# Loading the first weights of a quantised feed-forward during the attention stage before it

**Profiler page.** How to read it: one execution, slowest core, us unless ns; L and a number is a source line. 1 busy time by engine, 2 the same in 40 slices (tenths; PEclk the granted TensorE clock), 3 DMA queues, 4 the chain that set the end, 5 groups by cost and what they waited for, 6 DMA issues and landing times. The chain is left out here.

```text
span 3401.8 us, 54336 instructions
## 1 busy us (share of the span) xinstructions
PE 3014.5 (89%) x17744; PEld 2189.0 (64%) x17844; DVE 2115.3 (62%) x4069; ACT 1739.4 (51%) x4719; POOL 1559.0 (46%) x1101
## 2 busy tenths in 40 slices
PE   7997999999999993777799898898997899869999
PEld 6775555555556551333677777787776777757777
DVE  5444777777777763887577767767675666542221
ACT  4444666766667664454445444445443777631111
POOL 2222555555555550111477777677786444400000
PEclk9998999999999997899899999999998999979999
DMA  2111000000000003111422322322322211131000
GB/s 87 38 61 41 7 25 12 25 12 25 12 14 23 12 13 130 40 46 41 149 78 87 137 72 88 127 86 86 111 87 84 82 52 52 38 138 37 37 25 13
DMA packets 76091, 198.33 MB, mean 58 GB/s; under 512 B 5792, under 2 KB 7328, under 8 KB 72736
## 3 DMA queue, kind: packets, MB, share of 16 engines
q1 hardware_dynamic: 75936, 196.27, 16.9%
HBM read 162.56 MB, written 33.69 MB: 58 GB/s over the span
## 5 line engine op out<-in xcount | busy, mean ns | idle before, releaser
L1689 POOL TENSOR_TENSOR sb_terms<-sb_terms 128x1040 f32<-128x1040 f32 (+2 forms) x160 | 615.8, 3849 | 249.7 <-DVE sb_terms L1772 242.1
L815 POOL TENSOR_TENSOR ma_probs<-ma_probs,ma_rsum 128x512 f32<-128x512 f32 x512 | 523.8, 1042 | 401.4 <-DVE ma_rsum L835 399.4
L829 DVE TENSOR_REDUCE ma_negmax<-ma_scores 128x1 f32<-128x512 f32 x512 | 342.9, 675 | 136.5 <-PE ma_scores L1024 136.1
L925 ACT ACTIVATE ma_probs<-ma_scores,ma_negmax 128x512 f32<-128x512 f32 x512 | 360.1, 703 | 47.6 <-DVE ma_negmax L829 47.5
L1772 DVE TENSOR_SCALAR sb_terms<-sb_idx,sb_table 128x520 f32<-128x520 int32 x512 | 352.9, 760 | 42.7 <-DMA sb_idx<-in_tm_indices 42.7
L1034 PE MATMUL ma_work<-ma_ident,ma_probs 128*128 128x128 f32 x2048 | 270.9, 276 | 23.1 <-POOL ma_probs L815 16.3
L1034 PEld LDWEIGHTS ma_work<-ma_ident,ma_probs 128*128 128x128 f32 x2048 | 233.6, 141 | 81.5 <-ACT ma_probsT L954 39.2
L1968 PE MATMUL sb_ring<-sb_xnT_high,sb_w_high 128*128 128x512 f32 x512 | 211.5, 413 | 36.2 <-DVE sb_w_low L1729 34.7
L1045 PE MATMUL ma_obank<-ma_probsT,ma_v 128*64 128x512 f32 x1024 | 233.8, 598 | 1.5 <-DVE ma_oT_low L854 1.5
L1968 PE MATMUL sb_ring<-sb_xnT_high,sb_w_low 128*128 128x512 f32 x512 | 206.7, 404 | 0.0
L1968 PE MATMUL sb_ring<-sb_xnT_low,sb_w_high 128*128 128x512 f32 x512 | 206.6, 403 | 0.0
(11 more groups left out here) (378 smaller groups left out, 7708.2 us busy)
## 6 DMA issues: line engine op xcount, KB each, us to landing
sb_w_raw<-in_sb_packs SPq DMA_DIRECT2D x66, 768.0 KB, 4.7
sb_wv_raw<-in_sb_w_quads SPq DMA_DIRECT2D x16, 1024.0 KB, 6.5
sb_idx<-in_tm_indices SPq DMA_DIRECT2D x32, 260.0 KB, 5.1
looked_up<-sb_found SPq DMA_DIRECT2D x32, 260.0 KB, 5.1
tm_row_low<-looked_up SPq DMA_DIRECT2D x5, 1040.0 KB, 12.1
sa_x<-in_x SPq DMA_DIRECT2D x4, 1024.0 KB, 9.4
sa_xres<-in_x SPq DMA_DIRECT2D x4, 1024.0 KB, 7.5
stream<-sa_y SPq DMA_DIRECT2D x4, 1024.0 KB, 5.1
```

The lines of the kernel that those rows point to most:

```text
L815: pool.tensor_tensor(probs[:, r, :], probs[:, r, :], rsum[:, r:r + 1].broadcast_to([P, D]), ALU.mult).then_inc(probs_ready, 1)
L829: dve.tensor_reduce(negmax[:, u % KEPT:u % KEPT + 1], scores[u % RING][:, :], AX.X, ALU.max, negate=True).then_inc(negmax_ready, 1)
L925: act.activation(probs[:, r, :], scores[u % RING][:, :], ACT.Exp, bias=negmax[:, r:r + 1], accum_out=sums[:, r:r + 1]).then_inc(exps_ready, 1)
L1689: pool.tensor_tensor(out, left, right, ALU.add).then_inc(sums_made, 1)
```

**Timings so far.**

| | us |
|---|---|
| median of 3 runs (3399.01 to 3401.53) | 3400.06 |
| the profiled execution's own time | 3403.49 |
| its span | 3401.8 |
| TensorE busy | 3014.5 (89%) |
| VectorE busy | 2115.3 (62%) |
| ScalarE busy | 1739.4 (51%) |
| GpSimd busy | 1559.0 (46%) |

**Computes.**

```python
x = x + _L0_xattn_ref(_layernorm(x), ctx_2048, W_q, W_kv, W_out, b_out)   # along the model axis
x = x + _L0_ffn_ref(_layernorm(x), w1, b1, w2, b2)

def _weight_quant(w):
    scale = jnp.clip(jnp.mean(jnp.abs(w)), EPS_W)
    return jnp.clip(jnp.round(w / scale), -1, 1) * scale
def _bitlinear(x, w, b):
    xq = _activation_quant(_layer_norm(x))
    return jnp.einsum('bsd,fd->bsf', xq, _weight_quant(w)) + b
h = jax.nn.gelu(_bitlinear(x, w1, b1), approximate=False)     # w1: 2048 x 512
return _bitlinear(h, w2, b2)                                  # w2: 512 x 2048
```

**Patch.** The buffer of w1 and its semaphore move out of the feed-forward into a holder that is opened before the attention and closed after the feed-forward; closing it clears its semaphore and runs one more barrier of all engines. The load of w1 is issued by the attention's queue in its last batch, behind the load of that batch's residual and ahead of its last store. The feed-forward no longer issues it; ScalarE waits on the same semaphore as before. The attention's own buffers now lie beside the held one.

```diff
-def model_axis_attention(nc, x_in, ctx, wq, wkv, w_out, b_out, x_out):
+def model_axis_attention(nc, x_in, ctx, wq, wkv, w_out, b_out, x_out, next_w, next_w_t, next_w_in):
...
             over_batches(sp, batch)
+            sp.dma_start(next_w[:, :, :], next_w_t.rearrange("(k p) n -> p k n", p=P)).then_inc(next_w_in, 16)
             store(BATCHES - 1)
             sp.wait_ge(stored, 16 * BATCHES + 16)
...
-def bit_mlp(nc, x_in, w1_t, b1, w2_t, b2, x_out):
+def bit_mlp(nc, x_in, w1f, w1_in, b1, w2_t, b2, x_out):
...
-        w1f = st.sb("w1f", [P, KD, F])
...
             sp.dma_start(x[:, :], x_in[0]).then_inc(x_in_s, 16)
-            sp.dma_start(w1f[:, :, :], w1_t.rearrange("(k p) n -> p k n", p=P)).then_inc(w1_in, 16)
             sp.dma_start(w2f[:, :, :], w2_t.rearrange("(k p) n -> p k n", p=P)).then_inc(w2_in, 16)
...
+    run(0)
+    with Stage(nc, "carried") as held:
+        a["bm_w1_tile"], a["bm_w1_in"] = held.sb("bm_w1", [P, KD, 4 * D]), held.sem("bm_w1_in")
+        run(1)
+        run(2)
+    for n in range(3, len(STAGES)):
+        run(n)
```

More of the change, by code:

```diff
@@ L1165, in bit_mlp @@
         y_bank = st.bank("y_b")
-        w1_in, w2_in, b_in, x_in_s, xres_in, stored = (st.sem(s) for s in ("w1_in", "w2_in", "b_in", "x_in", "xres_in", "stored"))
+        w2_in, b_in, x_in_s, xres_in, stored = (st.sem(s) for s in ("w2_in", "b_in", "x_in", "xres_in", "stored"))
         consts, made = st.sem("consts"), st.sem("made")
@@ L2339 @@
                                         a["sa_w_proj_t"][:, 2 * D:3 * D], a["sa_w_out_t"], 32 ** -0.5, True),
-    lambda nc, a, x, y: model_axis_attention(nc, x, a["ctx"], a["ma_wq"], a["ma_wkv"], a["ma_w_out"], a["ma_b_out"], y),
-    lambda nc, a, x, y: bit_mlp(nc, x, a["bm_w1_t"], a["bm_b1"], a["bm_w2_t"], a["bm_b2"], y),
+    lambda nc, a, x, y: model_axis_attention(nc, x, a["ctx"], a["ma_wq"], a["ma_wkv"], a["ma_w_out"], a["ma_b_out"], y,
+                                             a["bm_w1_tile"], a["bm_w1_t"], a["bm_w1_in"]),
+    lambda nc, a, x, y: bit_mlp(nc, x, a["bm_w1_tile"], a["bm_w1_in"], a["bm_b1"], a["bm_w2_t"], a["bm_b2"], y),
     lambda nc, a, x, y: self_attention_128(nc, x, a["sb_packs"], a["sb_w_quads"], a["sb_b_heads"], a["sb_b_out"], y,
@@ L2352, in build, with run @@
     a = dict(a, looked_up=nc.dram_tensor("looked_up", [SLICES, P, SLICE], F32, kind="Internal").ap())
[L2353 to L2358, removed]
+    streams = [a["x"]] + [nc.dram_tensor(f"stream{n}", [BATCHES, P, D], F32, kind="Internal").ap()
+                          for n in range(len(STAGES) - 1)] + [out]
+    def run(n):
+        STAGES[n](nc, a, streams[n], streams[n + 1])
+    run(0)
[5 more added lines that the diff above has]
+        run(n)
 def kernel(**inputs):
```

**Forecast.** The prediction took the kernel, where the change acts, as bound by a transfer, the load of w1. Its terms, 3400.1 - 13.0 + 1.0, gave 3388.1 us; it predicted 3388 us, between 3383 and 3394 us.

**Outcome.** About level: a run takes 0.35% less time than it did.

| | before | after |
|---|---|---|
| median of 7 runs each, us | 3400.85 (3399.01 to 3406.20) | 3390.30 (3384.93 to 3393.38) |
| ratio of after to before | | 0.9965, 95% interval 0.9955 to 0.9975 |
| the profiled execution's own time, us | 3403.49 | 3384.93 |
| its span, us | 3401.8 | 3383.2 |

The change saves 10.5 us in the medians. The ratio is not that of the two medians (which is 0.9969): applied to 3400.85 us, 0.9965 says 11.9 us and its interval 8.5 to 15.3 us. The profiled execution of after happens to be the fastest of its seven, so the difference of the two spans, 18.6 us, is not what the change is worth. What belongs to it is read at the place where it acts.

The account below looks back on a forecast made before the run.

Parts of the forecast that it names:

- The wait for w1: Head of the feed-forward: ScalarE's magnitudes of w1 begin at about 1294.5 us, 13.0 us earlier, all on the path.
- The barrier: Between the feed-forward's last store and the next stage: one more clearing and barrier, estimated to cost 1 us.
- The reading of w2: Feed-forward: w2 lands near 1307.5 us, ScalarE asks at about 1309.9 us; it holds with 2 us to spare.
- milder loss: Feed-forward: a late w2, or ScalarE starting late on its new code, would leave some 3392 us.
- the strongest way to a slower kernel: Attention: moved buffers run slower; 5% on GpSimd's multiplications would be 26 us, about 3414 us; chance of slower 0.03.

**Why the prediction was right.**

The main cause is that ScalarE no longer waits for w1. Before, the feed-forward's first work on ScalarE stood still for 13.08 us after the stage had begun, until 4 MB had landed; with the load moved into the attention's last batch it begins after 0.01 us. Everything behind it follows at the same distance: the first clipping of w1 begins 1308.93 - 1293.27 = 15.66 us into the stage where it began 1323.12 - 1294.40 = 28.72 us into it, 13.06 us sooner. The stage as a whole became 11.9 us shorter (329.2 to 317.3 us), and the kernel 10.5 us (3400.85 to 3390.30 us, ratio 0.9965, 0.9955 to 0.9975).

- **The wait for w1 makes the gain.** It was forecast as 13.0 us and read as 13.07 us. The prediction put the load where the queue was nearly empty, to land some 25 us before it was wanted; it landed at 1252.57 + 13.0 = 1265.6 us, 27.7 us before. Three kernels bear it out. With the held buffer and the extra barrier kept but w1 loaded in its old place, the wait came back at 12.93 us and the kernel took 3402.27 us against 3402.99 us before. With w1 issued just behind the attention's last store, ScalarE waited 9.94 us, and the kernel took 3398.89 us, 4.1 us less than before (0.7 to 7.1 us by its interval), where 3.14 us of waiting had gone. With w1 early and the feed-forward's queue filled up again by a second copy that nobody reads, the kernel took 3388.14 us, 14.9 us less than before (9.2 to 20.4 us): the gain was all there. TensorE's clock is not the cause: its mean granted clock over the feed-forward was 0.85 before and after.

- **The barrier** was estimated at 1 us. From the issue of the feed-forward's last store to the next stage's first load there are 3.16 us before (1620.52 to 1623.68 us) and 3.55 us after (1607.08 to 1610.63 us): it costs 0.4 us. The sum as a whole came out nearer than its terms: -13.0 + 1.0 = -12.0 us was forecast and the stage became 11.9 us shorter, because a loop 0.8 us longer, which the prediction did not have, made up for the barrier's smaller price. That the two cancel is luck.

- **The reading of w2 named the wrong deadline.** The prediction held that w2 must land before ScalarE asks for it, at about 1309.9 us, "with 2 us to spare". On the trace w2 landed at 1293.70 + 14.1 = 1307.8 us and was asked for at 1308.72 us, so the margin was under 1 us; w2 took 14.1 us where the prediction had carried over w1's 12.6 us, and why was not tried. But that was not the deadline that sets the time. With the second copy of w1 put ahead of w2 in the queue, w2 came 8.65 us late for ScalarE, and VectorE waited 0.16 us, because it takes w2's scale only after it has quantised the first batch's rows. So w2 may land some 8 us after ScalarE asks for it. The prediction's milder loss, a late w2 or a late start of ScalarE that would leave some 3392 us, did not come: w2 was not late, made late it kept the gain, and ScalarE began 0.01 us into the stage. The median alone, 3390.3 us, lies between 3388 and 3392 us and could not have told; the trace does.

- **The attention did not slow down**, which the prediction had named as the strongest way to a slower kernel, neither from its buffers' new place nor from 4 MB written beside its last batch: from its first load to the feed-forward's it took 972.4 us before and 970.8 us after, and 972.6 us with the early load and the second copy of w1.

- **What stays between 13.07 us and the measured gain.** The barrier took 0.4 us. The feed-forward's loop gave back some 0.8 us in the profiled execution: from the first statistics of its products to its last store 260.4 us before (1360.10 to 1620.52 us) and 261.2 us after (1345.90 to 1607.08 us); that this comes of the change is not shown. 13.07 - 0.4 - 0.8 = 11.9 us is what the stage became shorter, and what the ratio says. The 10.5 us of the medians are inside the interval of 8.5 to 15.3 us, and the rest can't be told from the scatter of stages that the change doesn't touch: everything outside the feed-forward took 3072.6 us in the profiled execution before, 3065.9 us after, and 3067.8 to 3076.6 us in the three other kernels.

On the order in the queue, the trace of the kernel before shows w1 landing 12.6 us after its issue and w2, issued 0.5 us later, after 23.4 us; with the early load and a second copy of w1 in its old place the two figures were 12.6 and 23.3 us. The Trainium skill states in "DMA: Bandwidth & Descriptors", section "Queues, rings and completion order", that each DMA engine consumes the descriptors of one ring in their order, which is not yet an order of landing. The trace agrees: w2 landed 11.3 us behind w1.

**What to carry to other kernels.**

An operation that needs a whole matrix before it can start makes the matrix's load a wait at the head of its stage. The load is worth moving ahead by just what its first reader waits from the stage's first instruction, here 13 us, less 0.4 us for one more barrier, for 32 KB held in each partition over the stage before, and issuing it a little earlier buys just that little. For the loads behind it, don't stop at the first engine that waits: follow the result to where it is first needed on the path, and take the slack from there. And where a change acts in one stage of many, compare that stage's length: the others moved by up to 10.7 us in sum between the five profiled executions, nearly as much as the change is worth.

**What the runs showed of the hardware that was not expected.**

The queue's instruction for the 1 MB bias took 13.40 us in the kernel before, with two loads of 4 MB issued ahead of it, and 4.42 us in the changed kernel, with one:

```profile
1295.86 13.40 SPq L1199 DMA_DIRECT2D bm_b_bc<-in_bm_b  x1
```

So SyncE itself was held up longer when more was outstanding. With w1 issued just behind the attention's last store it still took 11.26 us, and with the early load and a second copy of w1 ahead of w2 11.37 us. Only the second bias stood behind it, and no engine waited for that, so it cost nothing here; the cause was not tried.

Two loads of 4 MB one behind the other moved at 360 to 429 GB/s in the full slices of 2.75 us of the kernel before, on a chip of which one core was at work. The Trainium skill, "DMA: Bandwidth & Descriptors", section "Where 436 GB/s comes from", gives about 358 GB/s as what binds transfers between HBM and SBUF, and 435 GB/s for the fabric. Every full slice passes the first figure and stays under the second; for one core at work the measurement decides.
